# Score mask ahead of the state updates, and a convolution mask folded into ScalarE's activations, in a vision-tower kernel

**Trace summary.** One profiled execution on the slowest core, in us unless ns is written; L12 is line 12 of the kernel. 1 busy time (PEld: TensorE's weight loads), 2 busy tenths in 40 slices (PEclk: granted clock), 3 DMA queues, 4 the chain that ended last, 5 costly groups with the idle time before them and its releaser, 6 DMA issues.

```text
span 741.5 us, 20982 instructions
## 1 busy us (share of the span) xinstructions
PE 603.1 (81%) x8312; PEld 464.1 (63%) x8312; DVE 574.4 (77%) x1413; ACT 326.3 (44%) x588; POOL 364.3 (49%) x255
## 2 busy tenths in 40 slices
PE   3991698889879898889888899888987979866785
PEld 2570477657757677647766677657765767654564
DVE  2547689997796789997776779998778689976777
ACT  3552332345556433355546523444565622224343
POOL 0004645779048145779139144779338244679200
PEclk9995699999999999999999989999999999998898
DMA  5325101001250421001160431001160410000005
GB/s 185 127 86 117 57 2 58 3 1 64 79 90 2 101 74 59 2 1 55 62 115 2 87 86 60 1 3 45 55 131 2 88 30 2 2 2 1 1 2 115
DMA packets 77669, 38.08 MB, mean 51 GB/s; under 512 B 69382, under 2 KB 76166, under 8 KB 76294
## 3 DMA queue, kind: packets, MB, share of 16 engines
q1 hardware_dynamic: 77314, 36.02, 19.0%
q10 hardware_dynamic: 260, 0.72, 0.3%
HBM read 19.95 MB, written 16.78 MB: 50 GB/s over the span
## 4 chain that ended last, share of the span: by engine, by line
PE 35%; DVE 31%; issue 15%; POOL 13%; DMA 3%; ACT 1%; POOLq 1%; SPq 0%; DVEq 0%; ACTq 0%
POOL st L455 7%; PE ps L1234 5%; DVE st L739 5%; PE ps L1252 4%; PE ps L1278 4%; PE pt L1288 4%; POOL xn L459 3%; PE pa L1267 3%; DVE P L957 3%; DVE scores L965 3%; DVE y L774 3%; DVE st L746 2%; PE ps L1299 2%; PE pa L1181 2%; PE pv L1224 2%
## 5 line engine op out<-in xcount | busy, mean ns | idle before, releaser
L482 POOL TENSOR_TENSOR qk<-terms 128x256 f32<-128x256 f32 x64 | 47.8, 748 | 156.8 <-DVE terms L924 155.4
L455 POOL TENSOR_TENSOR st<-st,half 128x16 f32<-128x16 f32 x32 | 96.0, 3003 | 30.0 <-DVE st L748 29.7
L633 ACT ACTIVATE V<-pa 128x256 f32<-128x256 f32 x64 | 24.5, 383 | 168.9 <-DVE terms L924 168.9
L676 ACT ACTIVATE terms<-ps,b1t 128x512 f32<-128x512 f32 x128 | 80.6, 683 | 33.8 <-PE ps L1392 33.8
L450 POOL TENSOR_TENSOR xn<-X,st 128x1024 f32<-128x1024 f32 x23 | 43.7, 1902 | 80.2 <-DVE st L741 80.1
L1267 PE MATMUL pa<-wproj,xT 64*128 64x192 f32 x512 | 63.0, 366 | 24.1 <-ACT V L633 22.6
L1425 PEld LDWEIGHTS pa<-w2t,terms 128*64 128x64 f32 x2048 | 75.8, 143 | 9.3 <-issue 0.8
L1425 PE MATMUL pa<-w2t,terms 128*64 128x64 f32 x2048 | 76.7, 228 | 0.0
L1392 PE MATMUL ps<-xT,w1t 64*128 64x256 f32 x512 | 76.2, 419 | 0.0
L789 DVE TENSOR_TENSOR taps<-ps,cst 126x320 f32<-126x320 f32 (+1 forms) x104 | 45.5, 478 | 32.1 <-PE ps L1234 31.8
L957 DVE SCALAR_TENSOR_TENSOR P<-P,ps 64x64 f32<-64x64 f32 x256 | 55.6, 217 | 18.9 <-PE ps L1299 14.7
(11 more groups left out here) (169 smaller groups left out, 1320.1 us busy)
## 6 DMA issues: line engine op xcount, KB each, us to landing
X<-h_scratch SPq DMA_DIRECT2D x32, 256.0 KB, 4.9
out_dram<-yraw SPq DMA_DIRECT2D x32, 256.0 KB
h_scratch<-strip SPq DMA_DIRECT2D x48, 160.0 KB, 1.8
sq<-in_x_dram SPq DMA_DIRECT2D x7, 1024.0 KB, 5.2
yraw<-in_x_dram SPq DMA_DIRECT2D x1, 1024.0 KB, 7.0
cos_t<-in_position_tables_dram SPq DMA_DIRECT2D x1, 1024.0 KB, 7.2
sin_t<-in_position_tables_dram SPq DMA_DIRECT2D x1, 1024.0 KB, 9.2
cst<-in_small_constants_dram ACTq DMA_DIRECT2D x1, 695.0 KB
```

Of the source, the lines that this page charges most:

```text
L455: nc.gpsimd.tensor_tensor(st[:, q, 4, :], st[:, q, 3, :], half[:, 0:2 * CQ], ALU.pow).then_inc(s_rstd, 1)
L676: nc.scalar.activation(hid[:, k % 2, h, :, :], ps[:, 2 * (k % 2):2 * (k % 2) + 2, 256 * h:256 * h + 256], ACT.Gelu_apprx_tanh, bias=b1t[:, ...
```

**Timings so far.**

| what | us |
|---|---|
| median of 3 runs | 743.72 |
| lowest, highest | 742.78, 749.27 |
| the profiled execution's own time | 743.27 |
| its span in the profile | 741.5 |
| TensorE matmul busy | 603.1 (81%) |
| VectorE busy | 574.4 (77%) |
| GpSimd busy | 364.3 (49%) |
| ScalarE busy | 326.3 (44%) |

**Task.**

```python
# x: (8, 64, 64, 64)
y = einsum('oc,bchw->bohw', conv1_w, x) + conv1_b
y = relu(batch_norm(y))                                  # 16 channels
wdyn = einsum('ok,bkhw->bohw', conv2_w, y) + conv2_b     # 9 weights per pixel
h = einsum('bckhw,bkhw->bchw', unfold3x3(x), wdyn).reshape(8, 4096, 64)
h = concatenate([cls_tok, h], axis=1)
z = layernorm(h)
Q, K, V = xpos_rope(z @ W_Q), xpos_rope(z @ W_K, downscale=True), z @ W_V
h = h + einsum('bnm,bmv->bnv', (Q @ K^T) * decay, V)     # decay[n, m] = GAMMA ** (n - m), n >= m
z = layernorm(h)
w = z @ wr + br                                          # router: the top half of the tokens less one
h = h + z + scatter(gelu(z[sel] @ w1 + b1) @ w2 + b2, times w[sel])
```

**Patch.** In each retention step VectorE masks the scores of slot k-2 before it updates the states of slot k-1. The mask of the convolution is multiplied into batch norm's scale and bias once, per column class; ScalarE then writes `y3` itself, with three activations per convolution, each over every third column, and VectorE's `y3_mask` and the buffer `y_raw` go. Of each later pair's eight convolutions the last three are issued among the first three strips. VectorE's last piece of a pair's result stands at the start of the next retention, behind the same instruction as before; half of a later image is loaded during the feed-forward part before.

```diff
+        bn3 = sb("bn3", [128, 2, 3])
...
+        AHEAD = 7
+        CONV_AHEAD = 5
...
             def ffn(j, more):
                 if more:
                     load_tokens((j[0], j[1] + 1))
+                    if not is_last((j[0], j[1] + 1)):
+                        load_image((j[0], j[1] + 2), halves=(0,))
                 store_result(j)
...
             def retention(j):
                 if not is_last(j):
-                    load_image((j[0], j[1] + 1))
+                    load_image((j[0], j[1] + 1), halves=(1,) if pair(j) else (0, 1))
...
             def relus(j, ns=range(NCONV)):
                 for n in ns:
                     act.wait_ge(s_conv, at(j, NCONV, n + 1))
-
-                    act.wait_ge(s_y3, at(j, NCONV, n - 1))
-                    if n == 0:
-
-                        act.wait_ge(s_app, at(j, NG, 0))
-                    nc.scalar.activation(y_raw[:, n % 2, :], pa[:, n % 2, :], ACT.Relu,
-                                         bias=bns[:, 3:4], scale=bns[:, 2:3]).then_inc(s_yraw, 1)
+                    r0 = n * ROWS_PER_CONV
+                    src = pa[:, n % 2, :].rearrange("p (g w) -> p g w", w=WS)
+                    dst = y3[:, r0:r0 + ROWS_PER_CONV, :].rearrange("p h (b w) -> p (h b) w", w=WS)
+                    for rw in range(3):
+                        last = nc.scalar.activation(dst[:, :, rw:WS:3], src[:, :, rw:WS:3], ACT.Relu,
+                                                    bias=bn3[:, 1, rw:rw + 1], scale=bn3[:, 0, rw:rw + 1])
+                    last.then_inc(s_y3, 1)
 
             def involution(j, norm2=True):
                 if norm2:
-                    relus(j)
+                    relus(j, range(CONV_AHEAD))
...
+                        if norm2 and CONV_AHEAD + g < NCONV:
+                            relus(j, (CONV_AHEAD + g,))
...
+            after(11)
+            nc.vector.tensor_tensor(bn3[:, :, :], const("ymask")[:, 0:3].unsqueeze(1).broadcast_to([128, 2, 3]),
+                                    bns[:, 2:4].unsqueeze(2).broadcast_to([128, 2, 3]),
+                                    ALU.mult).then_inc(s_bn3, 1)
...
                 for k in range(NSLOT + 3):
                     if 1 <= k < NSLOT:
                         rotate(j, k)
-                    if 1 <= k < NSLOT:
-                        states(j, k - 1)
                     if 0 <= k - 2 < NSLOT:
                         mask_scores(j, k - 2)
-                    if k == NSLOT:
+                    if 1 <= k <= NSLOT:
                         states(j, k - 1)
-                    if not is_last(j) and k == NSLOT + 1:
-                        y3_mask((j[0], j[1] + 1), 0)
                     if 0 <= k - 3 < NSLOT:
                         add_residual(j, k - 3)
-                    if not is_last(j) and k > NSLOT:
-                        for n in ((1,), (2, 3))[k - NSLOT - 1]:
-                            y3_mask((j[0], j[1] + 1), n)
...
+                    if pair(j) > 0 and AHEAD + k < LR:
+                        result((j[0], j[1] - 1), AHEAD + k)
...
             def involution_and_router(j):
                 jn = (j[0], j[1] - 1)
-                for n in range(4, NCONV):
-                    y3_mask(j, n)
-                    if n == 4:
-                        ln_var(jn, 1, 2)
+                ln_var(jn, 1, 2)
                 ln_sum(jn, 1, 3)
...
             def conv(j, n):
 
-                pe.wait_ge(s_yraw, at(j, NCONV, n - 1))
+                pe.wait_ge(s_y3, at(j, NCONV, n - 1))
...
-                for n in range(5 if looped else 0, NCONV):
-                    conv(j, n)
+                if not looped:
+                    for n in range(NCONV):
+                        conv(j, n)
+                    pe.wait_ge(s_y3, at(j, NCONV, NCONV))
...
+                        if looped and CONV_AHEAD + k < NCONV:
+                            conv(j, CONV_AHEAD + k)
                         if looped and k >= NG - NFILL:
                             fill(jn, 1, k - NG + NFILL, pa[:, 1, :])
```

More of the change, by code:

```diff
@@ L182, in vit_tower @@
         taps = sb("taps", [128, 2, 2, HS, W])
-        y_raw = taps[:, :, :, :, :].rearrange("p r u h w -> p (r u h w)")[:, 0:1024].rearrange("p (r n) -> p r n", r=2)
         strip = sb("strip", [128, 4, HS, W])
@@ L267, in vit_tower @@
         s_strip = [sem(f"strip_stored{n}") for n in range(4)]
-        s_setup, s_gen_w = sem("setup_step"), sem("tap_weights_ready")
+        s_setup, s_gen_w, s_bn3 = sem("setup_step"), sem("tap_weights_ready"), sem("bn_by_column_class_ready")
         s_pad, s_blk = sem("image_padding_zero"), sem("image_cut")
         s_memz, s_zero = sem("weights_zeroed"), sem("tiles_zeroed")
-        s_conv, s_yraw = sem("conv1_done"), sem("relu_done")
+        s_conv = sem("conv1_done")
         s_y3 = sem("y3_ready")
@@ L286, in vit_tower @@
         s_mul, s_fin, s_cls = sem("ffn_weighted"), sem("result_ready"), sem("cls_result_ready")
-        counting = [s_x, *s_xl, s_out, *s_strip, s_blk, s_conv, s_yraw, s_y3, s_pt, s_patch, s_gen, s_taps, s_app,
+        counting = [s_x, *s_xl, s_out, *s_strip, s_blk, s_conv, s_y3, s_pt, s_patch, s_gen, s_taps, s_app,
                     s_strd, s_sum, s_mean, s_cent, s_sq, s_ss, s_var, s_rstd, s_norm, s_base, s_xt, s_xte, s_qkv,
@@ L362, in load, with load_image @@
                 sp.dma_start(dst, src).then_inc(s_load, 16)
-            def load_image(j, buffers=(sq, sq)):
+            def load_image(j, halves=(0, 1)):
                 sp.wait_ge(s_ss, at((j[0], j[1] - 1), NORMS, LQ))
-                for n, dst in enumerate(buffers):
+                for n in halves:
+                    dst = yraw[:, 0, :, :] if n == 1 and pair(j) == 0 else sq
                     if dst is sq:
@@ L404, in store_result @@
                         sp.dma_start(dst[:, cs, :], yraw[:, u, cs, :]).then_inc(s_out, 16)
-            load_image((0, 0), (sq, yraw[:, 0, :, :]))
+            load_image((0, 0))
             for u in range(2):
@@ L709, in first @@
                     cut_image((0, 0), 1, b)
-                act.wait_ge(s_setup, 11)
+                act.wait_ge(s_bn3, 1)
                 relus((0, 0))
@@ L768, in normalise @@
                                         ALU.mult).then_inc(s_norm, 1)
[L770 to L778, removed]
             def mask_taps(j, g, u):
@@ L783, in mask_taps @@
                 dve.wait_ge(s_gen, at(j, 2 * NG, 2 * g + u + 1))
-                if g == 0:
-                    dve.wait_ge(s_y3, at(j, NCONV, NCONV))
                 dve.wait_ge(s_app, at(j, NG, g - 1))
@@ L795, in involution @@
             def involution(j):
-                for n in range(NCONV):
-                    y3_mask(j, n)
                 for g in range(NG):
@@ L1003, in retention, with result @@
                         router_sum(j, q)
+            def result(j, r):
+                dve.wait_ge(s_yev, at(j, NQ, NQ // LR * (r + 1)))
+                nc.vector.tensor_tensor(piece(yraw, r), piece(yraw, r),
+                                        wsel[:, :, 1 + CP * r:1 + CP * r + CP].unsqueeze(3).broadcast_to([128, 2, CP, D]),
+                                        ALU.mult).then_inc(s_mul, 1)
+                dve.wait_ge(s_mul, at(j, LR, r + 1))
+                dve.wait_ge(s_base, at(j, LQ, r * LQ // LR + 1))
+                nc.vector.tensor_tensor(piece(yraw, r), piece(yraw, r), piece(base, r),
+                                        ALU.add).then_inc(s_fin, 1)
             def router_sum(j, q):
@@ L1153, in ffn @@
                     first_state(nx)
[L1154 to L1164, removed]
+                for r in range(AHEAD if more else LR):
+                    result(j, r)
+                if more:
+                    rotate(nx, 0)
             walk(first, retention, involution_and_router, ffn)
@@ L1207, in involution @@
                 jn = (j[0], j[1] - 1)
-                for n in range(5 if looped else 0, NCONV):
-                    conv(j, n)
+                if not looped:
+                    for n in range(NCONV):
+                        conv(j, n)
+                    pe.wait_ge(s_y3, at(j, NCONV, NCONV))
                 pe.wait_ge(s_gen_w, 1)
-                pe.wait_ge(s_yraw, at(j, NCONV, NCONV))
                 pe.wait_ge(s_h2, at(j, NSLOT, 0))
@@ L1373, in ffn @@
                     pe.wait_ge(s_taps, at(nx, 2 * NG, 2 * NG))
-                    pe.wait_ge(s_yraw, at(nx, NCONV, NCONV))
+                    pe.wait_ge(s_y3, at(nx, NCONV, NCONV))
                     pe.wait_ge(s_patch, at(nx, NG, NG))
@@ L1451, in class_token @@
             def class_token():
-                pe.wait_ge(s_yraw, at((0, 0), NCONV, NCONV))
+                pe.wait_ge(s_y3, at((0, 0), NCONV, NCONV))
                 pe.wait_ge(s_load, N_SETUP_LOADS)
```

**After the run.** Change in run time: -4.2%.

The changed kernel took 714.75 us (median of 4 runs, 712.48 to 715.92) beside 746.33 us for the kernel before (median of 4, 742.78 to 749.27): ratio 0.9575, 95% interval 0.9517 to 0.9634, so 4.25% faster. The profiled execution of the changed kernel has a span of 710.7 us, 30.8 us less than before.

The account below looks back on a forecast made before the run. Gains were bounded by TensorE: 6.4 us waiting for the score mask, 5.6 us idle per hand-over. 743.7 - 4 (retention) - 9 (hand-overs) + 1 (first pair) = 731.7 us; predicted 731.5 us, range 723 to 741.

Parts of the forecast that it names:

- steps that TensorE paces gain nothing: Retention steps: only steps that also hold a LayerNorm sum gain from the mask going first; those paced by TensorE gain 0.
- bounded by 6.4 us: Retention steps: TensorE's idle time before the scores put down to the score mask, 6.4 of 9.5 us, caps the gain.
- 4 us were taken: Retention steps: gain assumed from masking scores before the state updates, within the 6.4 us bound.
- 9 us were forecast for three: Three hand-overs between pairs: 3 us gained at each as VectorE's eight convolution masks go, 9 us in all.
- The bound of 5.6 us each: Each hand-over: TensorE busy 14.94 of 17 us in tail, 30.46 of 34 in strips, so at most 5.6 us goes.
- the 3 us taken: Each hand-over between pairs: gain assumed, below the bound of 5.6 us.
- let TensorE pay in the strips for the three convolutions: Strips: three convolutions moved there cost TensorE 1.08 us each.
- 0.9 to 1.15 us per convolution: ScalarE, each convolution: three activations of about 170 elements take this, against 775 ns before.
- strongest other way: Activations at 0.6 us make ScalarE pace tail, first three strips and first pair: 762 us; chance of slower overall 0.07.
- 1 us was forecast: First pair: eight longer ScalarE turns may cost 1 us.

**Why the prediction was wrong.**

The direction was right and the size was not: 731.5 us forecast (the sum itself gives 731.7), 714.75 us measured, 31.6 us less than the 746.33 us beside it instead of 12.

**The main cause.** The largest part of the gain, about half, came because a ring between two engines was opened in the retention steps: TensorE's scores (queries times keys) waited for the mask of the slot before, VectorE did that mask only behind the state updates, and these waited for TensorE's keys-values product, which stands behind the scores. An ordinary step took 3.54 us by this ring, and takes 3.16 us with the mask first. The move of the mask alone brought the kernel from 744.24 to 730.23 us; it took 14.2 us from the four retention stages and nothing from the hand-overs between pairs. The changed kernel with the mask put back behind the updates took 732.43 us, against 714.75 us, with the retention stages back at 231.7 us. The other half came at the hand-overs.

**The step that failed.** The prediction let only steps after a LayerNorm sum gain: "steps that TensorE paces gain nothing. So the gain is bounded by 6.4 us". The bound was the idle time ahead of the scores' matmuls that the profile puts down to the mask. But the wait stood mostly in another row of the same page: the scores' weight loads were idle 24.1 us before, labelled "issue", and 0.7 us after; some 7 us of that reappeared ahead of the projection. No row was given for the ordinary steps being TensorE's. It was busy 6.88 of 7.07 us in two of them, which looks full, yet a wait of 0.36 us stood ahead of the scores' loads in each; VectorE with 6.31 us was not full either, and both waited on each other once in a step. The four retention stages fell by 15.9 us, where 4 us were taken: 8.7 us of it in ordinary steps, which were to gain nothing, and 4.5 us in steps with a LayerNorm sum, about what was taken for these.

**The hand-over between pairs.** 9 us were forecast for three and 14.6 us were measured (148.6 to 134.0 us). The mechanism, VectorE's masks holding back the convolutions, was as told; the size was not. The bound of 5.6 us each, TensorE's idle time, held: 4.9 us went, and the 3 us taken were a guess below it. With all eight convolutions put back ahead of the strips the kernel took 721.02 us and a hand-over 47.0 us, so the spreading gives about 2.4 us of each and the masks' move most of the rest. The forecast let TensorE pay in the strips for the three convolutions, about 3 us; yet the strips stayed at 35 us, as TensorE's idle time in them fell from 3.54 to 1.28 us.

**ScalarE's three activations.** 0.9 to 1.15 us per convolution were taken from a plain copy of 256 elements at 383 ns. One of 160 or 192 elements with bias and scale took 570 to 586 ns; back to back they run at about 0.43 to 0.46 us (18 of them in 7.78 us), 1.4 us a convolution. So the forecast's strongest other way, 0.6 us each and 762 us in all, was nearly right for one activation alone and wrong for three in a row. The Trainium skill, "ScalarE: Activation LUTs", section "What ACT_TABLE_LOAD costs", gives 186 ns plus 0.833 ns an element and about 93 ns for each pointer operand; by that an estimate of 505 to 532 ns, some 10% under what the trace shows. In later pairs the tail hid this: TensorE was busy in 9.60 of its 9.60 us. In the first pair it did not: ScalarE's copy of the first slot's turned queries and keys came at 95.8 us instead of 92.7, 3.1 us later, where 1 us was forecast. The two other kernels with these activations have it at 95.1 us (all convolutions ahead of the strips) and 95.7 us (mask behind the updates), the one with the mask's move alone at 93.3 us; so about 2 to 3 us come with the activations.

**The remaining 3.4 us** were gained in the feed-forward parts and at the end, for which the forecast had no term. Their cause is open; the early load of half an image was not tried by itself.

**What to carry to other kernels.**

When two engines hand work back and forth, write down the ring of waits of one step with its durations before calling either engine the limit: if the sum is the step time and neither engine is full, reordering one queue can shorten every step. Read idle time in the rows of weight loads too, also where the profile names no releaser. Not every such row belongs to the ring: ahead of the keys-values product the loads stood idle 10.3 us before and 10.4 us after, 0.17 us in a step, so compare the rows of two orders before pricing one:

```profile
L1299 PEld LDWEIGHTS ps<-V,qk 128*64 128x64 f32 x512 | 21.0, 142 | 11.3 <-issue 10.3 <-ACT V L633 0.7
```
```profile
L1293 PEld LDWEIGHTS ps<-V,qk 128*64 128x64 f32 x512 | 20.8, 141 | 11.2 <-issue 10.4 <-ACT V L641 0.3
```

Before moving a product in TensorE's queue, price the new order of products itself.

**What the runs showed of the hardware.**

The order of TensorE's products changed their time. A step's projection, scores, turn, keys-values and output take 3.16 us in the changed kernel, where TensorE is busy all the time; with keys-values moved between projection and scores TensorE was equally full and took 3.52 us a step, and with keys-values between scores and turn 3.31 and 3.39 us in two steps. Projection and scores contract over 64 rows, the others over 128; that the changes between the two cost the time in the first of these was not isolated, and would not explain the second.

A VectorE product of two SBUF operands took 2.63 us in place of a median of 0.69 us while GpSimd multiplied in SBUF. The Trainium skill, "SBUF — State Buffer", section "SBUF: two separate sides", says that the two engines share a port pair that is locked for a whole instruction, for a VectorE operation with two SBUF inputs against a GpSimd operation that reads SBUF. The trace agrees: the convolution mask of the kernel before that started at 320.31 us ended at 322.94 us, while two GpSimd products of together 5.13 us ran from 320.03 us. VectorE's residual addition at 322.87 us, which has one operand in PSUM, took its usual 0.41 us beside the same products; in the changed kernel, where the masks are gone, GpSimd's two products took 4.69 us. No run here took GpSimd's product away.
